# Routed experts in 39 tiles of 128 slots with tokens as the stationary operand, weight loads skipped while the expert stays, conversions one at a time, weighted values two iterations behind

**Profile.** How to read it: one execution, slowest core, us unless ns; L and a number is a source line. 1 busy time by engine, 2 the same in 40 slices (tenths; PEclk the granted TensorE clock), 3 DMA queues, 4 the chain that set the end, 5 groups by cost and what they waited for, 6 DMA issues and landing times.

```text
span 4722.0 us, 71919 instructions; the slowest of 8 cores (4692.0 to 4722.0 us)
## 1 busy us (share of the span) xinstructions
PE 3655.0 (77%) x28138; PEld 2136.7 (45%) x28138; DVE 940.8 (20%) x2192; ACT 1324.6 (28%) x1639; POOL 561.6 (12%) x647
## 2 busy tenths in 40 slices
PE   2652220566999998778999989989988989888897
PEld 1320000233444444443444434457666666666765
DVE  2300000121343433423010112221111111111111
ACT  1110000455998999981000000001110110111010
POOL 0000000000000000000300000022222232232221
PEclk9875655787999999998999999999999999999999
DMA  9599999999122220206999955569999999999997
GB/s 167 116 114 122 121 121 131 122 120 134 54 70 68 69 77 29 59 2 112 107 129 122 120 108 146 143 216 297 300 293 287 306 295 292 302 299 298 294 304 217
DMA packets 114149, 788.65 MB, mean 167 GB/s; under 512 B 15648, under 2 KB 16160, under 8 KB 48800
## 3 DMA queue, kind: packets, MB, share of 16 engines
q0 software_dynamic: 75952, 656.52, 66.7%
q1 hardware_dynamic: 37872, 127.54, 9.2%
HBM read 879.37 MB, written 237.58 MB: 237 GB/s over the span
## 4 chain that ended last, share of the span: by engine, by line
PE 48%; DMA 29%; another core or an unknown queue 8%; ACT 6%; issue 4%; DVE 3%; POOL 2%; DVEq 0%; ACTq 0%; SPq 0%; POOLq 0%
DMA guB<-gu_b,gidx 15%; PE psS L736 10%; PE psV L828 9%; DMA wqr<-wq_b 7%; PE psS L813 6%; ACT pb L898 5%; PE psV L780 5%; PE psV L650 4%; PE psS L635 4%; PE psQ L696 3%; DMA xb<-x 2%; DMA sgu_sb<-sgu 2%; DMA x2s<-x_r 2%; PE psV L622 2%
## 5 line engine op out<-in xcount | busy, mean ns | idle before, releaser
L898 ACT ACTIVATE pb<-psS 128x1024 bf16<-128x1024 f32 x1024 | 1020.1, 1023 | 710.8 <-PE psS L635 683.9
L813 PE MATMUL psS<-xgT,guB 128*128 128x256 bf16 x8096 | 948.0, 282 | 138.5 <-DMA guB<-gu_b,gidx 137.4
L813 PEld LDWEIGHTS psS<-xgT,guB 128*128 128x128 bf16 x8096 | 815.9, 101 | 271.5 <-issue 149.2
L736 PE MATMUL psS<-xlnT,sgu_sb 128*128 128x512 bf16 x2816 | 616.8, 382 | 45.1 <-DMA sgu_sb<-sgu 26.9
L696 PE MATMUL psQ<-xlnT,wqr 128*128 128x512 bf16 x768 | 306.6, 399 | 258.7 <-DMA wqr<-wq_b 246.4
L650 PE MATMUL psV<-va,pb 128*128 128x65 bf16 x8192 | 433.0, 195 | 86.3 <-ACT pb L898 65.8
L650 PEld LDWEIGHTS psV<-va,pb 128*128 128x128 bf16 x8192 | 344.0, 98 | 303.9 <-issue 271.5
L929 ACT ACTIVATE sl<-psS 128x256 bf16<-128x256 f32 x253 | 97.2, 384 | 1316.5 <-PE psS L813 1316.5
L736 PEld LDWEIGHTS psS<-xlnT,sgu_sb 128*128 128x128 bf16 x2816 | 276.6, 98 | 383.0 <-issue 57.5
L828 PE MATMUL psV<-dnr,hT 128*128 128x512 bf16 x2024 | 440.6, 379 | 1.0 <-DVE hT L1273 1.0
L635 PE MATMUL psS<-qT,kT 64*128 64x512 bf16 x2048 | 409.4, 396 | 0.0
(11 more groups left out here) (133 smaller groups left out, 1981.5 us busy)
## 6 DMA issues: line engine op xcount, KB each, us to landing
gu_b<-gu POOLq DMA_DIRECT2D x88, 1024.0 KB, 40.7
dn_b<-dn POOLq DMA_DIRECT2D x32, 1408.0 KB, 48.4
xb<-x SPq DMA_DIRECT2D x32, 1024.0 KB, 17.4
wqr<-wq_b SPq DMA_DIRECT2D x64, 512.0 KB, 6.1
sgu_sb<-sgu POOLq DMA_DIRECT2D x22, 1024.0 KB, 21.1
x_r<-xb SPq DMA_DIRECT2D x16, 1024.0 KB, 8.6
x2s<-x_r SPq DMA_DIRECT2D x64, 256.0 KB, 3.8
out<-osb SPq DMA_DIRECT2D x64, 256.0 KB, 2.5
```

Of the source, the lines that this page charges most:

```text
L736: ins = t.matmul(ps, sgu[:, o:o + P], xln((tb + 1) % 4, kc, 0, 512), start=(kc == 0), stop=(kc == KC - 1))
L813: ins = t.matmul(ps, gubuf(n)[:, D * part + P * kc:D * part + P * (kc + 1)], xgT(j)[:, TS * kc:TS * (kc + 1)], start=(kc == 0), stop=(kc = ...
L898: own.mark(s.activation(pb[:, 1024 * (it % 3):1024 * (it % 3 + 1)], psS[:, 1024 * (it % 2):1024 * (it % 2 + 1)], AF.Exp, scale=SCALE), s_ex)
```

**Old kernel.**

| what | us |
|---|---|
| time, median of 3 runs | 4733.9 |
| time of the profiled execution | 4723.53 |
| its span (slowest core, 2) | 4722.0 |
| first query projection matmul (L622) starts | 284.1 |
| first projection matmul within attention (L696) starts | 849.7 |
| first routed gate/up matmul (L813) starts | 3125.4 |
| TensorE busy, share of the span | 3655.0 (77%) |
| exponentials on ScalarE (L898), busy | 1020.1 |
| routed gate/up matmuls (L813), busy | 948.0 |
| routed down matmuls (L828), busy | 440.6 |
| shared gate/up matmuls (L736), busy | 616.8 |

**Task.**

```python
x = x + attention(layernorm(x))            # 32 query heads, 8 key/value heads, D_HEAD = 64
                                           # softmax part mixed with a memory part
h = layernorm(x)                           # [2048, 2048]
probs = softmax(h @ router_w.T)            # 8 experts
topk_w, topk_idx = top_k(probs, 2); topk_w = topk_w / sum(topk_w)
def expert_step(acc, ws):
    gw, uw, dw, ce = ws                    # [2048,1408], [2048,1408], [1408,2048], [tokens]
    out = silu(h @ gw) * (h @ uw) @ dw
    return acc + ce[:, None] * out
shared = silu(h @ s_gate_w + b) * (h @ s_up_w + b) @ s_down_w + b
x = x + (sum over experts) + shared
```

**Modification.** The routed work is cut into 39 tiles of 128 slots, where the transposed token rows are the stationary operand and 352 weight columns move; the hidden rows are then transposed on TensorE. All routed weights lie in pieces of one size, 12 an expert (8 gate/up, 4 down), 96 in all. The index of a piece whose expert is that of the tile before is put past the bound of the indirect DMA, whose out-of-range rows are not moved, so the piece stays in SBUF. Conversions are issued one at a time, each after the one before has landed, 62 of them paced by the head pairs of attention, 30 between the shared expert's weight loads and 4 behind them. In attention the weighted values run two iterations behind the scores instead of one. Buffer placement and the layout made on the host are left out of the diff here.

```diff
-DNW = IC * 512
-TS = 256
-NJ = 23
-NSLOT = NJ * TS
-NSUB = NSLOT // P
-UNITS = NE * (IC + 4)
-GN = 9
+GC = 352
+NG = 4
+NPC = 2 * NG + 4
+PW = KC * GC
+EI = IC * P
+NJ = 39
+NSLOT = NJ * P
+UNITS = NE * NPC
...
+HCH = {"h0": (0, 2), "h1": (2, 5), "h2": (5, 8), "h3": (8, 11)}
...
             g.wait_ge(s_cq[oc % 4], 16 * (oc // 4))
             g.dma_start(wq_b[oc], wq_d[oc]).then_inc(s_cq[oc % 4], 16)
 
-        def convert(lo, hi):
-
-            for u in range(lo, hi):
-                e, k = u // (IC + 4), u % (IC + 4)
-                if u >= 4:
-                    g.wait_ge(s_cv[u % 4], 16 * (u // 4))
-                if k < IC:
-                    o = (e * IC + k) * P
-                    g.dma_start(gu_b[o:o + P, :], gu_d[o:o + P, :]).then_inc(s_cv[u % 4], 16)
-                else:
-                    o = (e * 4 + k - IC) * P
-                    g.dma_start(dn_b[o:o + P, :], dn_d[o:o + P, :]).then_inc(s_cv[u % 4], 16)
+        def convert(u):
+
+            if u >= 1:
+                g.wait_ge(s_cv[(u - 1) % 2], 16 * ((u - 1) // 2 + 1))
+            g.dma_start(ew_b[P * u:P * (u + 1), :], ew_d[P * u:P * (u + 1), :]).then_inc(s_cv[u % 2], 16)
...
-        g.wait_ge(s_ln, 13)
-        convert(0, 84)
-
-        g.wait_ge(s_x2[2], 64)
-        load_sgu(0)
-        load_sgu(1)
-        done = 84
+        for u in range(62):
+            g.wait_ge(s_pv, NT * u + 1)
+            convert(u)
+            if u == 58:
+                g.wait_ge(s_x2[2], 64)
+                load_sgu(0)
+                load_sgu(1)
+        done = 62
         for c in range(2, SC):
             load_sgu(c)
-            convert(done, min(done + 2, UNITS))
-            done = min(done + 2, UNITS)
+            for _ in range(2 if c % 2 else 1):
+                convert(done)
+                done += 1
...
+        last_row = g.to_reg(UNITS * P - 1)
+
+        def load_piece(j, c):
+
+            if j >= 1:
+                if c < 2 * NG:
+                    g.wait_ge(s_du if c % 2 else s_dg, NG * (j - 1) + c // 2 + 1)
+                else:
+                    g.wait_ge(s_dd, 4 * (j - 1) + c - 2 * NG + 1)
             g.indirect_dma_start(
+                out=piece(c), out_offset=None, in_=ew_b,
+                in_offset=bass.IndirectOffsetOnAxis(ap=gidx[:, NPC * j + c:NPC * j + c + 1], axis=0),
+                bounds_check=last_row, oob_is_err=False).then_inc(s_ew[c], 16)
 
...
+        g.wait_ge(s_h, len(SEQ))
+        for c in range(3):
+            load_piece(0, c)
         g.wait_ge(s_d, NT)
...
+        for c in range(4, NPC - 1):
+            load_piece(0, c)
         for i in range(4):
             g.wait_ge(s_ost[i], 16 * NT)
+        load_piece(0, NPC - 1)
         for j in range(NJ):
+            for c in range(NPC):
+                if j + 1 < NJ:
+                    load_piece(j + 1, c)
+                if j >= 1 and c == 2:
+                    add_rows(j - 1)
+                if c == 4 and j + 2 < NJ:
                     gather_x(j + 2)
+        add_rows(NJ - 1)
...
                 scores(G, tc)
+                if it >= 2:
+                    weighted(it - 2)
                 if qi < NB * KC:
                     if tc == 0:
                         t.wait_ge(s_wq[qi % 2], 16 * (qi // 2 + 1))
@@ -714,8 +726,7 @@
                     t.wait_ge(s_ln, NT + T + 1)
                     t.wait_ge(s_jev, JP[("tr", T, h)])
                     transposes(NT + T, h, psJ).then_inc(s_j, 1)
-                if it >= 1:
-                    weighted(it - 1)
+        weighted(NB * NP * NT - 2)
         weighted(NB * NP * NT - 1)
...
+        def turn(j, k):
+
+            key = (j, k)
+            before = TB[key][1]
+            if before is not None:
+                t.wait_ge(s_xtev, before + 1)
+            ps = turn_bank(key)
+            if k[0] == "x":
+                if k == "x0":
+                    t.wait_ge(s_xg[(j + 1) % 2], 16 * ((j + 1) // 2 + 1))
+                for q in range(8):
+                    o = P * (8 * (k == "x1") + q)
+                    ins = t.transpose(ps[:, 64 * q:64 * (q + 1)].bitcast(BF16), xg(j + 1)[:, o:o + P], ident[:, :])
+            else:
+                lo, hi = HCH[k]
+                t.wait_ge(s_dh, NG * j + int(k[1]) + 1)
+                for q in range(lo, hi):
+                    ins = t.transpose(ps[:, 64 * (q - lo):64 * (q - lo + 1)].bitcast(BF16),
+                                      hrow[:, P * q:P * (q + 1)], ident[:, :])
             ins.then_inc(s_xt, 1)
 
         t.wait_ge(s_jev, JP["rank"] + 1)
+        turn(-1, "x0")
+        turn(-1, "x1")
         t.wait_ge(s_o, 4 * NT)
+        t.wait_ge(s_h, len(SEQ))
+
+        def gate_up(j, gg):
+            n = NG * j + gg
+            if gg == 0:
+                t.wait_ge(s_xtev, TN[(j - 1, "x1")] + 1)
+            for part in range(2):
+                t.wait_ge(s_ew[2 * gg + part], 16 * (j + 1))
+                if n >= 2:
+                    t.wait_ge(s_dsil if part == 0 else s_dh, n - 1)
+                o = 1024 * part + 512 * (n % 2)
+                w = piece(2 * gg + part)
+                for kc in range(KC):
+                    ins = t.matmul(psS[:, o:o + GC], xgT(j)[:, P * kc:P * (kc + 1)], w[:, GC * kc:GC * (kc + 1)],
+                                   start=(kc == 0), stop=(kc == KC - 1))
+                ins.then_inc(s_dg if part == 0 else s_du, 1)
+
+        def down(j, dc, lo, hi):
+            if lo == 0:
+                t.wait_ge(s_ew[2 * NG + dc], 16 * (j + 1))
+                if 4 * j + dc >= 2:
+                    t.wait_ge(s_yd if dc % 2 else s_ya, 2 * j + dc // 2)
+            w = piece(2 * NG + dc)
+            for c in range(lo, hi):
+                ins = t.matmul(psV[:, 512 * (dc % 2):512 * (dc % 2 + 1)], hT[:, P * c:P * (c + 1)],
+                               w[:, 512 * c:512 * (c + 1)], start=(c == 0), stop=(c == IC - 1))
+            if hi == IC:
+                ins.then_inc(s_dd, 1)
+
         for j in range(NJ):
+            gate_up(j, 0)
+            gate_up(j, 1)
+            turn(j, "h0")
             if j + 1 < NJ:
+                turn(j, "x0")
+            gate_up(j, 2)
+            turn(j, "h1")
+            if j + 1 < NJ:
+                turn(j, "x1")
+            gate_up(j, 3)
+            turn(j, "h2")
+            t.wait_ge(s_xtev, TN[(j, "h1")] + 1)
+            down(j, 0, 0, 5)
+            turn(j, "h3")
+            t.wait_ge(s_xtev, TN[(j, "h2")] + 1)
+            down(j, 0, 5, 8)
+            t.wait_ge(s_xtev, TN[(j, "h3")] + 1)
+            down(j, 0, 8, IC)
+            for dc in range(1, 4):
+                down(j, dc, 0, IC)
 
 
...
-        own.mark(v.scalar_tensor_tensor(
-            didx[:, :].rearrange("p (j c) -> p j c", c=4), texp[:, :].unsqueeze(2).to_broadcast([P, NJ, 4]),
-            float(4 * P), icon[:, 0:4].unsqueeze(1).to_broadcast([P, NJ, 4]), ALU.mult, ALU.add))
-        own.mark(v.scalar_tensor_tensor(
-            gidx[:, :].rearrange("p (j c) -> p j c", c=IC), texp[:, :].unsqueeze(2).to_broadcast([P, NJ, IC]),
-            float(IC * P), icon[:, :].unsqueeze(1).to_broadcast([P, NJ, IC]), ALU.mult, ALU.add), s_rt)
+        own.mark(v.memset(same[:, 0:1], 0.0))
+        own.mark(v.tensor_tensor(same[:, 1:NJ], texp[:, 1:NJ], texp[:, 0:NJ - 1], ALU.is_equal))
+        own.settle()
+        own.mark(v.tensor_scalar(texp[:, :], texp[:, :], float(NPC * P), None, ALU.mult))
+        own.settle()
+        own.mark(v.scalar_tensor_tensor(texp[:, :], same[:, :], SKIP, texp[:, :], ALU.mult, ALU.add))
+        own.settle()
+        own.mark(v.tensor_tensor(
+            gidx[:, :].rearrange("p (j c) -> p j c", c=NPC), texp[:, :].unsqueeze(2).to_broadcast([P, NJ, NPC]),
+            icon[:, :].unsqueeze(1).to_broadcast([P, NJ, NPC]), ALU.add), s_rt)
```

More of the change, by code:

```diff
@@ L95, with turn_tables @@
 JB, JP = job_tables()
+def turn_tables():
+    place, on_bank, last = {}, {}, {}
+    seq = [(-1, "x0"), (-1, "x1")]
+    for j in range(NJ):
+        seq += [(j, k) for k in ("h0", "x0", "h1", "x1", "h2", "h3") if k[0] == "h" or j + 1 < NJ]
+    for n, key in enumerate(seq):
+        bank = 0 if key[1] in ("h0", "h1", "h2") or key == (-1, "x0") else 1
+        place[key] = n
+        on_bank[key] = (bank, last.get(bank))
+        last[bank] = n
+    return place, on_bank
+TN, TB = turn_tables()
+HCH = {"h0": (0, 2), "h1": (2, 5), "h2": (5, 8), "h3": (8, 11)}
 SEQ = [(0, 0), (0, 1), (0, 2), (1, 0), (0, 3), (1, 1), (1, 2), (1, 3)] + [
@@ L156, in build_program @@
     wei = per.sb("wei", [P, 8], F32)
-    thr = per.sb("thr", [P, 8], F32)
+    thr = per.sb("thr", [P, 16], F32)
     jcon = per.sb("jcon", [P, NJ], F32)
-    icon = per.sb("icon", [P, IC], F32)
+    icon = per.sb("icon", [P, NPC], F32)
     lgt = per.sb("lgt", [P, NT * 8], F32)
-    tabs = per.sb("tabs", [P, 2 * NSUB], I32)
-    tini = per.sb("tini", [P, 2 * NSUB], I32)
+    tabs = per.sb("tabs", [P, 2 * NJ], I32)
+    tini = per.sb("tini", [P, 2 * NJ], I32)
     stat = per.sb("stat", [P, 4 * 24], F32)
```

(183 more changed lines are left out.)

68 lines of the change are left out of this document (13 added, 55 removed).

**Predicted.** The prediction saw the DMA engines, full at 1.00, as the bound before attention and in the routed stage. Its sum was 4,734 - 430 - 75 + 50 - 255 = about 4,020 us, range 3,860 to 4,230.

**Outcome.** The median fell from 4733.9 to 3760.0 us (10 runs each). In some executions the cores of one die show a lower granted clock for a stretch and take longer; the ratios and the times of the experiments leave them out.

What follows compares the result with a forecast made beforehand.

Steps and rivals of the forecast that it cites:

- the three places of the gain: Time before attention, the attention stage and the routed experts: forecast savings of 430, 75 and 255 us.
- four terms of the sum: Stage changes added to 4,734 us: -430 before attention, -75 in attention, +50 in the shared experts, -255 in the routed stage.
- The start: -430 forecast: Before attention: no conversions issued, first 16 projections some 100 us instead of 420, attention starting near 420 us instead of 850.
- Attention: -75 forecast: Attention stage: one conversion per head pair nearly fills the DMA engines; 1,190 us instead of 1,265.
- the weighted values two iterations behind the scores give little: In attention: the longer delay of the values gains little, as both engines are over 90% busy there.
- the 1 to 2 us of waiting per head pair: In attention: a conversion needs about 14 us of a pair's 17.4, leaving 1 to 2 us of waiting a pair.
- The shared expert: +50 forecast: Shared experts: conversions one at a time hold up the weight loads in the same queue, costing 50 us.
- The routed stage: -255 forecast: Routed experts: 1,597 us at DMA share 1.00 become 1,340, with slots falling from 5,888 to 4,992.
- 948 + 441 us: Routed-stage groups before the change, forecast to become about 1,160 us with equal columns per slot and fewer slots.
- The 80 us for transposes: Routed stage: 27 transposes a tile were forecast to add about 80 us.
- The 100 us for waits: Routed stage: some 100 us for the first weights, eight expert changes and the turn of the hidden rows.
- The way to slower: Routed stage: skipped loads hold DMA as long as real ones, 39 tiles 2,500 us, total about 5,180; slower 0.03.

**Why the prediction was wrong.**

The direction and the three places of the gain were right; the time, 3760 us, lies below the forecast range of 3,860 to 4,230 us around 4,020, because four terms of the sum were too cautious and all in one direction. The main cause of the measured outcome has two parts. In the first 1461 us (-650 us), conversions (GpSimd's casting transfers of the expert weights) no longer hold the DMA engines without a pause while the projection weights load: going back to four in flight from the start made the kernel 4263.9 us, which is 504 of the 974 us, 493 of them in this stretch. In the routed stage (-346 us), weights stay while the expert stays: with no load skipped the kernel took 4811.9 us. Of the first 1461 us, 157 us are gained with four in flight too: some 58 belong to the weighted values two iterations behind; for the rest, the smaller amount converted up to there is a likely reason that no run tested alone.

- **The start: -430 forecast, -482 measured.** It was said that the gain comes because no conversion is issued before attention, that the 16 projections take 100 us and attention begins near 420 us. The size was off: the projections took 64 us (284.3 to 347.9) at a granted clock of 1.00 (2.4 GHz), and attention's own projections began at 360 us. The cause was told only in part. Started as early as before but one at a time, conversions delayed attention only to 443 us, and the whole kernel took 3839.7 us; with two in flight it took 4259.0 us, with four 4263.9. Up to the end of attention, having one small conversion in flight instead of four is worth 406 us and the later start 86 us.
- **Attention: -75 forecast, -167 measured.** Two steps failed. That the weighted values two iterations behind the scores give little, as TensorE and ScalarE are over 90% busy, took a busy share for a bound: before the change TensorE's values matmuls waited 65.8 us for the exponential. With the values put back to one behind, attention took 1159 us instead of 1101 and that wait was 83.7 us. In the changed kernel it is 0.7 us, and 37.0 us of waiting for the exponential have moved to the scores. And the 1 to 2 us of waiting per head pair for weights, 64 to 128 us for the 64 pairs, came out as 11.0 us for the whole stage: a conversion paced by the head pair landed in 13 to 16 us, of the 17.2 of a pair, and left a pause for the weight load, which landed in about 5 us. In the pair from 478 us on, the conversion was through at 491 us and the load's 144 packets moved from 490 to 495 us.
- **The shared expert: +50 forecast, +22 measured.** The step named for it, conversions holding up the weight loads in the same queue, failed: the gate/up part hardly changed (669.6 us before, 664.8 us after), and TensorE did not wait for those loads. That a loss came all the same is luck. The down part went from 322.5 to 349.6 us: there TensorE waited 36.6 us for the vector engine's output step instead of 9.7, and that engine in turn 93.7 us instead of 49.6 for rows of the residual to land. The last conversions and the first expert weights move in the same time; that they are the reason is not shown.
- **The routed stage: -255 forecast, -346 measured.** The matmuls came out as forecast, 1,160 us against 766.0 + 392.9 = 1158.9, in part by luck: 948 + 441 us scaled by the slots give 1,178, and the granted clock rose from 0.94 to 0.99. The 80 us for transposes were added as if they stood alone; TensorE's busy time is 1186.5 us in all, so they add 28 us. The 100 us for waits were 57 us (1243.9 - 1186.5), 43 of them for weights. These two are the 95 us by which 1,340 was too high.
- **The way to slower, a skipped load that costs as much as a real one, did not come about.** With all loads real, a tile takes 59 us; with them skipped, 1243.9 / 39 = 31.9 us on average, and TensorE is busy 95% of the time.

The page "DMA: Bandwidth & Descriptors" of the Trainium skill, section "Queues, rings and completion order", states that each DMA engine takes turns between the queue rows that have work, a packet at a time. The trace agrees to the packet: with four conversions in flight, GpSimd's queue moved 1165 packets in 200 us and the queue of the weight loads 1168, with two in flight 1138 and 1137, before the change 1034 and 1038. Turns of this kind are no even share of the bytes, as a conversion's packet held 17.9 KB and a load's 3.6 KB: 20.84 MB against 4.26 MB. So a weight load of 512 KB (144 packets) came through only once in 24 to 25 us beside queued conversions, two in flight harmed as much as four, and what helps is a pause in the conversions: with one at a time it was 1006 packets against 2736.

The Trainium skill's page "DMA: Bandwidth & Descriptors", section "Anatomy of one DMA — SWDGE (gpsimd) path", puts about 2 us of fixed cost on a transfer issued from GpSimd, most of it the time until the last write is confirmed, so that one transfer at a time leaves such a pause. The trace shows the pause, and it was longer: with one conversion in flight, about 5 us passed between the last packet with data of one and the first of the next, filled with some 260 packets of the weight loads.

**What to carry to other kernels.**

Ask of bulk transfers in the background not how many bytes they move but how large their packets are beside yours and whether they ever leave the engines free: holding them to one small transfer at a time made each unit take a sixth longer here and gave back 400 us. Counting the packets of each queue in a window where both have work shows the share. Where two engines are each over 90% busy and wait for each other, one more iteration of slack can still be worth 5% of the stage. Smaller tiles pay only together with keeping what they would otherwise load again.

**What the runs showed of the hardware that was not expected.**

- Two DMA queues with work took turns packet by packet, whatever the packets held: 1165 packets of 17.9 KB against 1168 of 3.6 KB in 200 us. With conversions started before attention, a second transfer in flight therefore did as much harm as three more: projections waited 55.8 us with one, 283.0 with two, 276.9 with four in flight. A single transfer of four times the size, with packets of 32 KB, did the same harm as four (attention's end at 1953.1 and 1953.5 us).
- Skipped rows of an indirect load still appear as packets. The DMA line of the page, first the changed kernel, then the one without skipping:

```profile
DMA packets 130719, 517.93 MB, mean 133 GB/s; under 512 B 64624, under 2 KB 65136, under 8 KB 96880
```

```profile
DMA packets 130719, 1054.08 MB, mean 219 GB/s; under 512 B 17008, under 2 KB 17520, under 8 KB 49264
```

The number of packets is the same, and 64624 - 17008 = 47,616 = 31 x 12 x 128 of them are short instead of long: 31 of 39 tiles keep their expert. The bytes saved fit: 536.15 MB over 47,616 packets are 11.3 KB each, a row of a piece. TensorE waited 43 us in all for weights in the routed stage, skipped and real together, but GpSimd still spends 993 ns on each issue.
- TensorE's clock went with the weight waits. Over the 16 first projections the granted clock was 0.60 before the change (284 to 697 us; near the lower level, 1.2 of 2.4 GHz), with pauses of over 20 us between projections, and 1.00 after it (284 to 348 us, with no wait for weights over 2.3 us). In the routed stage it rose from 0.94 to 0.99 once most waits were gone, and with no load skipped it stood at 0.88 to 0.90 in three windows of 300 us.
